# Eight counted and eight gathered tiles per pair in the second layer of a two-layer graph network

**Trace summary.** How to read it: one execution, slowest core, us unless ns; L and a number is a source line. 1 busy time by engine, 2 the same in 40 slices (tenths; PEclk the granted TensorE clock), 3 DMA queues, 4 the chain that set the end, 5 groups by cost and what they waited for, 6 DMA issues and landing times.

```text
span 3354.3 us, 77646 instructions
## 1 busy us (share of the span) xinstructions
PE 2608.7 (78%) x21047; PEld 1959.6 (58%) x21048; DVE 2609.9 (78%) x5245; ACT 2078.1 (62%) x4551; POOL 2462.8 (73%) x2495
## 2 busy tenths in 40 slices
PE   5777777777777777777777777588888888888889
PEld 4555555555555555555555557366666666666668
DVE  7888888888888888888888887767777777767762
ACT  4666666666666666666666662467777777767762
POOL 7777777777777777777777776577777777777771
PEclk9999999999999999999999996699999999999996
DMA  3111111111111111111111110111111111111110
GB/s 96 28 27 28 29 27 27 27 29 27 27 27 27 29 27 27 28 28 29 27 27 28 29 27 16 32 21 21 20 20 20 21 20 20 21 20 21 21 20 24
DMA packets 195324, 89.83 MB, mean 27 GB/s; under 512 B 128399, under 2 KB 192752, under 8 KB 194800
## 3 DMA queue, kind: packets, MB, share of 16 engines
q0 software_dynamic: 78400, 47.52, 9.7%
q1 hardware_dynamic: 116754, 40.76, 5.0%
HBM read 82.44 MB, written 5.63 MB: 26 GB/s over the span
## 4 chain that ended last, share of the span: by engine, by line
POOL 28%; issue 27%; DVE 14%; DMA 12%; PE 11%; ACT 3%; DVEq 2%; POOLq 2%; ACTq 1%; SPq 0%
POOL z_split L425 18%; POOL z_split L511 10%; DMA z_split<-table,idx_last 6%; DMA z_split<-table,idx 6%; DVE space_edges L1089 5%; PE win_bank L690 4%; DVE space_edges L1082 3%; ACT space_keys L597 2%; PE banks L702 2%; PE last_bank L799 2%; PE banks L827 2%; DVE space_edges L1074 1%; POOLq L489 1%; DVEq L1037 1%; DVEq L995 1%
## 5 line engine op out<-in xcount | busy, mean ns | idle before, releaser
L425 POOL DMA_INDIRECT z_split<-table,idx x1568 | 1498.7, 956 | 506.4 <-issue 472.7
L511 POOL DMA_INDIRECT z_split<-table,idx x784 | 788.6, 1006 | 258.4 <-issue 226.2
L757 PE MATMUL banks<-w_sb,space_edges 128*128 128x256 f32 x3136 | 758.0, 394 | 265.7 <-DVE space_edges L1089 262.8
L757 PEld LDWEIGHTS banks<-w_sb,space_edges 128*128 128x128 f32 x3136 | 573.5, 192 | 424.4 <-ACT space_edges L574 175.5
L597 ACT ACTIVATE space_keys<-z_split,sh 128x24 f32<-128x24 f32 x1568 | 343.0, 301 | 747.0 <-DMA z_split<-table,idx 747.0
L827 PE MATMUL banks<-space_keys,is_part 128*128 128x462 bf16 x2058 | 536.3, 371 | 43.6 <-DVE space_keys L1228 29.3
L690 PE MATMUL win_bank<-onehot,space_keys 128*32 128x128 f32 x3136 | 380.3, 275 | 234.3 <-issue 222.8
L644 ACT ACTIVATE space_nodes<-banks 128x1386 bf16<-128x1386 f32 (+1 forms) x343 | 411.5, 1224 | 173.2 <-PE banks L827 168.1
L644 ACT ACTIVATE space_edges<-banks 128x1386 bf16<-128x1386 f32 (+1 forms) x343 | 409.5, 1223 | 173.5 <-PE banks L827 168.5
L690 PEld LDWEIGHTS win_bank<-onehot,space_keys 128*32 128x32 f32 x3136 | 327.5, 110 | 322.6 <-issue 322.1
L582 ACT ACTIVATE space_edges<-neg_iota,neg_loc 128x128 f32<-128x128 f32 x1568 | 477.5, 392 | 0.4 <-DVE fallback_rows L986 0.4
(11 more groups left out here) (147 smaller groups left out, 2575.9 us busy)
## 6 DMA issues: line engine op xcount, KB each, us to landing
z_split<-table,idx POOLq DMA_INDIRECT x2352
space_keys<-in_edge_t SPq DMA_DIRECT2D x196, 128.0 KB, 2.1
idx<-in_src SPq DMA_DIRECT2D x294, 4.0 KB
sh<-in_sh SPq DMA_DIRECT2D x196, 16.0 KB
table<-h_split SPq DMA_DIRECT2D x6, 384.0 KB, 2.3
x_nm<-in_x SPq DMA_DIRECT2D x1, 1568.0 KB, 6.9
table<-space_nodes SPq DMA_DIRECT2D x1, 1568.0 KB, 5.1
idx_last<-in_src_last SPq DMA_DIRECT2D x98, 0.5 KB
```

Of the source, the lines that this page charges most:

```text
L425: pool.indirect_dma_start(out=z[j][:, t, :], out_offset=None, in_=table_dram, in_offset=bass.IndirectOffsetOnAxis(ap=idx[j][:, t:t + 1], a ...
L511: pool.indirect_dma_start(out=z_split[u][:, t, :], out_offset=None, in_=table_2, in_offset=bass.IndirectOffsetOnAxis(ap=idx[u][:, t:t + 1] ...
L757: mm = pe.matmul(w_ps[q][:, t, :], hid[q][:, t * P:(t + 1) * P], w2_sb[:, :], start=True, stop=True)
```

**Old kernel.**

- time, median of 3 runs: 3364.67 us (3355.2 to 3367.03)
- profiled execution, span: 3354.3 us, 77,646 instructions
- busy PE / PEld: 2608.7 us (78%) / 1959.6 us (58%)
- busy DVE / ACT / POOL: 2609.9 us (78%) / 2078.1 us (62%) / 2462.8 us (73%)
- chain that ended last, by engine: POOL 28%, issue 27%, DVE 14%, DMA 12%, PE 11%, ACT 3%

**Reference program.**

```python
edge_index = jnp.stack([src, dst])
h = jnp.maximum(_layernorm(x, axis=-1), 0.0)
x = x + _L0_gnn_ref(h, edge_index, edge_attr_4, edge_attr_32, ...)
h = jnp.maximum(_layernorm(x, axis=-1), 0.0)
# second layer, _L1_gnn_ref(h, eps, src, dst):
neigh = jax.ops.segment_sum(feat[edge_src], edge_dst, num_segments=feat.shape[0])
x = x + ((1.0 + eps) * feat + neigh)
```

**Modification.** All eight tiles of the second group are counted, and the late ninth gather goes, with its index load, its one-hot and its matmul. The span of a counted tile falls from 14 to 12 target nodes, so a tile has 1,188 keys (3 x 396) instead of 1,386 (3 x 462). ACT alone takes the counts out of PSUM; DVE did the third bank of tiles 1 and 4. With eight tiles per pair the bank and buffer numbers repeat from pair to pair, and the loops of PE and DVE hold two pairs instead of four. The gathers no longer wait for the counted window.

```diff
-SPAN = 14
+SPAN = 12
-CTILES = TILES - 1
+CTILES = TILES
-OUT_DVE = (1, 4)
...
 # POOL
-                pool.wait_ge(s_idx[1][u], 16 * (2 * n + 1))
+                pool.wait_ge(s_idx[1][u], 16 * (n + 1))
...
-            def gather_last(u):
-                pool.indirect_dma_start(
-                    out=z_split[u][:, TILES, :], out_offset=None, in_=table_2,
-                    in_offset=bass.IndirectOffsetOnAxis(ap=idx_last[u][:, 0:1], axis=0),
-                ).then_inc(s_z[1][u], 16)
...
                     pool.wait_ge(s_win[1], 2 * n + u - 1)
                     pool.sem_inc(s_started, 1)
-                    pool.wait_ge(s_counted_win, 2 * n + u - 3)
-                    pool.sem_inc(s_started, 1)
                     gather_pair(n, u)
-                    gather_last(u)
...
 # ACT
-                    b = 2 if t in OUT_DVE else 3
                     act.wait_ge(s_counts_mm, CTILES * i + t + 1)
                     act.activation(
-                        counts[u][:, 0:b * SLOTS_BANK, t, :].rearrange("p (b s) n -> p b s n", b=b),
-                        counts_ps[(u + t) % 2][:, 0:b, 0:BANK_KEYS].rearrange("p b (s n) -> p b s n", n=SPAN),
+                        counts[u][:, :, t, :].rearrange("p (b s) n -> p b s n", b=3),
+                        counts_ps[t % 2][:, :, 0:BANK_KEYS].rearrange("p b (s n) -> p b s n", n=SPAN),
                         ACT.Copy).then_inc(s_counts_out, 1)
...
 # PE
-                pe.matmul(counted_win_ps, counted_sb[u][:, :], place[u][:, :], start=True, stop=False)
-                pe.matmul(counted_win_ps, z_split[u][:, TILES, :], onehot_2[u][:, TILES, :],
-                          start=False, stop=True).then_inc(s_counted_win, 1)
+                pe.matmul(counted_win_ps, counted_sb[u][:, :], place[u][:, :], start=True, stop=True)\
+                  .then_inc(s_counted_win, 1)
...
-                        pe.wait_ge(s_z[1][u], 16 * ((TILES + 1) * n + TILES))
+                        pe.wait_ge(s_z[1][u], 16 * TILES * (n + 1))
...
-            for i in range(6):
-                second_layer(i, i // 2, i % 2, i % 4)
-            with pe.Fori(1, (PAIRS - 2) // 4) as m:
-                for k in range(2, 6):
-                    second_layer(4 * m + k, 2 * m + k // 2, k % 2, k % 4)
+            for i in range(4):
+                second_layer(i, i // 2, i % 2)
+            with pe.Fori(2, PAIRS // 2) as n:
+                for u in range(2):
+                    second_layer(2 * n + u, n, u)
...
 # DVE
-                dve.tensor_scalar(onehot_2[u][:, TILES, :], iota_part[:, :], last_loc[:, bass.ds(i - 2, 1)],
-                                  None, ALU.is_equal).then_inc(s_place, 1)
...
-                    if t - 1 in OUT_DVE:
-                        if old and t - 1 == OUT_DVE[0]:
-                            dve.wait_ge(s_counted, i - 1)
-                        counts_out(tile - 1, u, t - 1)
...
-            with dve.Fori(1, (PAIRS - 2) // 4) as m:
-                for k in range(2, 6):
-                    second_layer(4 * m + k, k % 2, k % 4)
+            with dve.Fori(2, PAIRS // 2) as n:
+                for u in range(2):
+                    second_layer(2 * n + u, u)
```

More of the change, by code:

```diff
@@ L74, with build @@
 PIECES = [SLOTS * t // CTILES for t in range(CTILES + 1)]
-def build(nc, x, src, src_last, src_counted, dst_counted, dst_groups, dst_tiles, edge_t, sh, w1, b1, w2, b2, si0, si1, eps, out):
+def build(nc, x, src, src_counted, dst_counted, dst_groups, dst_tiles, edge_t, sh, w1, b1, w2, b2, si0, si1, eps, out):
     table_1 = nc.dram_tensor("table_1", (NODES, D), F32).ap()
@@ L168, in build @@
         place = [sb(f"place{u}", [SPREAD, WIN]) for u in range(2)]
-        z_split = [sb(f"z_split{u}", [P, TILES + 1, SPLIT], BF16) for u in range(2)]
+        z_split = [sb(f"z_split{u}", [P, TILES, SPLIT], BF16) for u in range(2)]
         z_fallback = sb("z_fallback", [P, TILES, SPLIT], BF16)
-        idx_last = [sb(f"idx_last{u}", [P, 1], I32) for u in range(2)]
-        last_loc = sb("last_loc", [P, PAIRS])
         idx_fallback = sb("idx_fallback", [P, TILES], I32)
@@ L184, in build @@
         msg = [in_keys(TILES, D) for j in range(2)]
-        onehot_2 = [oh[:, :, :].rearrange("p t n -> p (t n)")[:, 0:(TILES + 1) * WIN // 2].bitcast(BF16)
+        onehot_2 = [oh[:, :, :].rearrange("p t n -> p (t n)")[:, 0:TILES * WIN // 2].bitcast(BF16)
                     .rearrange("p (t n) -> p t n", n=WIN) for oh in onehot]
@@ L294, in build @@
         s_counts_out = sem("s_counts_out")
-        s_counts_dve = sem("s_counts_dve")
         s_counted = sem("s_counted")
@@ L362, in _ @@
                              h_split[:, a:b, :]).then_inc(s_table[1], 16)
-            def last_tile(n, u):
-                sp.dma_start(idx_last[u][:, :], src_last[2 * n + u - 2, :, :])\
-                  .then_inc(s_idx[1][u], 16)
             with sp.Fori(1, PAIRS // 2) as n:
                 for u in range(2):
-                    sp.wait_ge(s_z[1][u], 16 * ((TILES + 1) * n - 1))
+                    sp.wait_ge(s_z[1][u], 16 * TILES * n)
                     sp.dma_start(idx[u][:, :], src[4 * n + 2 * u, :, :]).then_inc(s_idx[1][u], 16)
[L374 to L377, removed]
             for c in range(CHUNKS):
@@ L473, in _ @@
             pool.tensor_scalar(keys, keys, -1.0, None, ALU.add).then_inc(s_keys, 1)
[L474 to L481, removed]
             pool.wait_ge(s_nm[0], CHUNKS)
@@ L525, in _ @@
                 gather_pair(i // 2, i % 2)
-                if i >= 2:
-                    gather_last(i % 2)
                 fallback(i)
@@ L794, in counted_sums @@
                     pe.wait_ge(s_counts_out, CTILES * i)
-                    pe.wait_ge(s_counts_dve, len(OUT_DVE) * i)
                     if not isinstance(i, int) or i >= 2:
@@ L807, in counted_window, with second_layer @@
                 pe.wait_ge(s_counted_sb, i - 1)
-                pe.wait_ge(s_place, 2 * (i - 1))
-                pe.matmul(counted_win_ps, counted_sb[u][:, :], place[u][:, :], start=True, stop=False)
-                pe.matmul(counted_win_ps, z_split[u][:, TILES, :], onehot_2[u][:, TILES, :],
-                          start=False, stop=True).then_inc(s_counted_win, 1)
-            def second_layer(i, n, u, r):
+                pe.wait_ge(s_place, i - 1)
+                pe.matmul(counted_win_ps, counted_sb[u][:, :], place[u][:, :], start=True, stop=True)\
+                  .then_inc(s_counted_win, 1)
+            def second_layer(i, n, u):
                 for t in range(CTILES):
-                    tile, b4 = CTILES * i + t, (CTILES * r + t) % KEYED
+                    tile, b4 = CTILES * i + t, t % KEYED
                     if t == 0:
@@ L822, in second_layer @@
                         pe.wait_ge(s_counts_out, tile - 1)
-                        if (t - 2) % CTILES in OUT_DVE:
-                            pe.wait_ge(s_counts_dve, len(OUT_DVE) * (i - (t < 2))
-                                       + OUT_DVE.index((t - 2) % CTILES) + 1)
                     for b in range(3):
-                        mm = pe.matmul(counts_ps[(u + t) % 2][:, b, 0:BANK_KEYS], is_part[b4][:, :],
+                        mm = pe.matmul(counts_ps[t % 2][:, b, 0:BANK_KEYS], is_part[b4][:, :],
                                        is_key[b4][:, b * BANK_KEYS:(b + 1) * BANK_KEYS],
@@ L859, in _ @@
                 pe.wait_ge(s_counted_acc, i - 2)
-                pe.wait_ge(s_z[1][i % 2], 16 * (TILES + 1) * (PAIRS // 2))
                 counted_window(i, i % 2)
@@ L1216, in one_hot, with keyed @@
                     ALU.is_equal).then_inc(s_onehot[1], 1)
-            def keyed(i, t, r):
+            def keyed(i, t):
                 if t >= CTILES:
-                    i, t, r = i + 1, t - CTILES, (r + 1) % 4
-                tile, b4, column_of = CTILES * i + t, (CTILES * r + t) % KEYED, TILES * i + t
+                    i, t = i + 1, t - CTILES
+                tile, b4, column_of = CTILES * i + t, t % KEYED, TILES * i + t
                 if not (isinstance(i, int) and tile < KEYED):
@@ L1229, in keyed @@
                                   None, ALU.is_equal).then_inc(s_keyed, 1)
[L1231 to L1237, removed]
             def place_counted(i, u):
@@ L1262, in base_of, with second_layer @@
                 return dve.value_load(table[0:1, i, j:j + 1], min_val=0, max_val=NODES - 1)
-            def second_layer(i, u, r):
+            def second_layer(i, u):
                 old = not isinstance(i, int) or i >= 2
                 for t in range(CTILES):
-                    tile = CTILES * i + t
-                    keyed(i, t + AHEAD, r)
+                    keyed(i, t + AHEAD)
                     if t < TILES // 2:
@@ L1302, in second_layer @@
                         counted_base = base_of(i - 2, 1)
-            dve.wait_ge(s_keys, 2)
+            dve.wait_ge(s_keys, 1)
             dve.wait_ge(s_column, 1)
@@ L1308, in _ @@
             for t in range(AHEAD):
-                keyed(0, t, 0)
```

(14 more changed lines are left out.)

**After the run.** Change in run time: -3.0%.

The changed kernel took 3259.1 us (median of four runs, 3256.03 to 3260.36); beside it the kernel before took 3359.93 us (3350.59 to 3367.03). The ratio is 0.9698, with a 95% interval of 0.9674 to 0.9722: 3.0% faster, about 101 us. The predicted 3,265 us was 6 us away.

What follows compares the result with a forecast made beforehand. GpSimd's gathers were taken as the bound; with 10.5 us per pair by them and 11.0 at worst, it took 10.8, 1.0 us less for some 96 pairs plus a few at the end: 3,265 us, range 3,215 to 3,320.

Steps and rivals of the forecast that it cites:

- POOL paces the kernel before: Second layer: GpSimd's nine back-to-back gathers set the time, some 11.8 us per pair; TensorE waits 1.40 us for the ninth.
- POOL alone would give 10.5 us per pair: Second layer after the change: eight gathers at 1.31 us each, so 10.5 us per pair by GpSimd alone.
- the loop of PE and ACT would come next: Second layer: TensorE and ScalarE's loop becomes the next limit, about 10.6 us per pair, 11.0 at worst with VectorE's turns.
- On TensorE that about cancels: TensorE's counting: one more tile per pair, each with 1,188 keys for 1,386, leaves its work about equal.
- the 10.1 us from which the sum started: TensorE and ScalarE's loop: a plain pair of 11.5 us less TensorE's 1.40 us wait before the window.
- Part of the 0.7 us shows: ScalarE's evictions: eight whole ones at 1.13 us, 9.0 us for 8.3; part of the added 0.7 us lengthens the pair.
- About 0.4 us per pair: TensorE and VectorE's loop turning every two pairs instead of four: about 0.4 us per pair in that chain.
- The way to end slower: ScalarE's waits stay on top of 9.3 us of work: 12.2 us per pair, about 3,400 us; chance of slower 0.04.

**Why the prediction was right in its time, and wrong about what comes next.**

The main cause: in the second layer POOL's indirect gathers, one after another, set the time of a pair, and the change takes one of nine away by counting that tile on PE and ACT, which had time to spare. The stretch from the first to the last gather fell from 1163.9 us (882 gathers, 1.320 us each) to 1062.65 us (784, 1.355 us each), 101.2 us, and the span by 95.7 us. Putting a ninth gather back into the changed kernel, which then fetches rows that nothing reads, brought the time to 3356.4 us, beside 3362.75 us for the kernel before. Taking the ninth gather out of the kernel before, with its index load, one-hot and matmul and with nothing counted in its place, gave 3247.3 us.

**That POOL paces the kernel before** was right: 11.8 us per pair from nine gathers of 1.31 us, with PE standing 1.40 us before its window sums until the late rows had landed. The nine-gather stretch confirms it at 1163.9 us / 98 = 11.9 us.

**That POOL alone would give 10.5 us per pair** had the right mechanism and missed a little in size. The price of a gather was taken as fixed, at 1.31 us. Over the whole stretch of the kernel before it was 1.320 us, and with the change it rose by 0.036 us, 28 us over 784 gathers, so that a pair takes 10.8 us. Of the 28 us, 21 are longer gathers (mean 1.038 us after, 1.012 us before over all 882) and about 10 are six gaps of 1.9 to 2.0 us in POOL's issue, which the kernel before does not have in this layer; less 2.7 us that the kernel before waited ahead of its last gather. A gather that starts while DVE compares the keys is often held: with the comparison cut from 1,188 columns to 24 in nearly all pairs the gathers took 0.949 us on average and the kernel 3188.1 us. How many comparisons there are does not decide it alone: with eight of them and nine gathers per pair the mean gather was 1.018 us busy, with seven and eight 1.023, with eight and eight 1.038. That the moments at which they meet make the difference is likely by the traces (the last section has them), and no run varied the moments alone. The Trainium skill says on the page "GPSIMD Engine Reference", in "Key points", that GpSimd shares its SBUF interfaces with VectorE and contends with VectorE's instructions in a two-port mode or with two SBUF inputs. This case agrees as far as the comparison goes: 0.089 us per gather goes with it. No run here shows which mode the comparison used.

**That the loop of PE and ACT would come next, at 10.6 to 11.0 us per pair,** was the step that failed. In this loop PE counts a tile into one of two groups of PSUM banks while ACT empties the other. The predicted 10.8 us per pair was a point between POOL's 10.5 and this loop's 11.0, and its agreement with the measured 10.8 is luck: the first was too low and the second not in play. With seven gathers instead of eight the changed kernel took 3139.4 us, 9.6 us per pair. There PE no longer waited for rows, and POOL waited for PE's windows instead. So the loop takes 9.6 to 9.7 us by itself, and about 1.1 us per pair of slack lies between it and POOL. Three terms were too large:

- "On TensorE that about cancels", for one more but smaller tile. PE's share of a tile fell by more than that. In the kernel before, and then in the kernel after, two tiles' count matmuls start 1.23 and 1.04 us apart:

```profile
2711.65 0.75 PE L827 MATMUL banks<-space_keys,is_part 128*128 128x462 bf16 x3
...
2712.88 0.75 PE L827 MATMUL banks<-space_keys,is_part 128*128 128x462 bf16 x3
```

```profile
2720.98 0.67 PE L783 MATMUL banks<-space_keys,is_part 128*128 128x396 bf16 x3
...
2722.02 0.67 PE L783 MATMUL banks<-space_keys,is_part 128*128 128x396 bf16 x3
```

At these distances eight tiles take PE 8.3 us, and seven took 8.6. So even the 10.1 us from which the sum started, a pair of the kernel before less its 1.40 us wait, was too much for a loop that takes 9.6 to 9.7.
- "Part of the 0.7 us shows", for ACT's whole evictions. An eviction of 1,188 elements does cost about what was estimated, 1.165 us in the groups and 1.08 back to back (4.32 us for four), where 1.13 was forecast. But ACT's work filled time in which it had waited for PE: its wait behind a window is 0.55 us with seven gathers, and was 2.25 us before.
- "About 0.4 us per pair" for the turn of the shorter loops. The cost of a turn was carried over from loops of four pairs, 2.13 us on DVE and a 0.71 us wait on PE. In loops of two pairs the turn is nearly gone, as DVE's timeline after shows:

```profile
2723.84 0.28 DVE L1190 TENSOR_SCALAR place<-iota_part,column 96x128 f32<-96x128 f16 x1
2724.28 0.25 DVE L1181 TENSOR_SCALAR is_part<-iota_part,src_part 128x128 bf16<-128x128 f16 x1 [0.17 <-issue]
```

The queues that fetch instructions point to the reason. Of the kernel before, in packets, MB and share of 16 engines' span:

```profile
q14 instruction: 150, 1.23, 0.1%
q8 instruction: 20, 0.33, 0.0%
```

and of the kernel after:

```profile
q8 instruction: 15, 0.25, 0.0%
q14 instruction: 15, 0.12, 0.0%
```

The loops of four pairs fetch their instructions anew at the turns; those of two pairs hardly do. The kernel before without its late gather, which keeps the four-pair loops, shows the 150 and 20 again, and all runs with two-pair loops the 15 and 15. The Trainium skill, on the page "Runtime: NRT & Kernel Launch" in "Instruction fetch mechanics", has it that a taken branch whose target lies outside the sequencer's small window of pages waits for a fetch; the packets and the 2.13 us agree with that. None of this moved the time here, since POOL paced either way.

**The way to end slower,** ACT's waits staying as they were on top of more work, 12.2 us per pair, did not come: a pair took 10.8 us. ACT's waits for PE were mostly PE's wait for rows passed on. ACT's idle time that PE ended, in the emptying of the banks, was 336.6 us before, 202.2 us after and 84.4 us with seven gathers.

**What to carry to other kernels.**

When an engine paces a loop, take what it issues as the unit: count the instructions, time the stretch between the first and the last, and price the change by the stretch and not by the busy mean alone. Before giving the next engine's chain a price, take from it the waits that only pass on the pace-setter's lateness, here PE's 1.40 us and most of ACT's 2.25 us, and scale each of its pieces for the change, those that shrink too. A cost per turn of a loop belongs to the length of that loop's body and does not carry over to a shorter one.

**What the runs showed of the hardware.**

- An indirect gather of 128 rows costs POOL 0.94 us undisturbed and 1.25 us from start to start. In the changed kernel 28% take over 1.1 us, up to 1.7, and 95% of these started during DVE's key comparison; with that comparison cut to 24 columns 1.4% take so long. What an engine with 30% idle time runs can so cost 71 us elsewhere.
- The moment of the start decides most of it. In the five kernels with the whole comparison (0.53 to 0.62 us each on average), 518 gathers between 2200 and 3120 us started with 0.2 to 0.5 us of a comparison still to run, and 517 of them took over 1.0 us; of 232 that started with more than that still to run, 4 did. With the comparison cut to 24 columns it was none of 48. The start is not all: with seven and with nine gathers per pair only 60% and 56% of the gathers over 1.1 us started during a comparison. All the others over 1.1 us, in all five kernels, had one running 0.9 us after their start.
- The price of a gather therefore differs between kernels that fetch the same way, from start to start and over the whole stretch: 1.267 us (short comparison), 1.320 (before), 1.323 (nine gathers), 1.339 (before without the late gather), 1.355 (after).
- Six gaps of 1.9 to 2.0 us in POOL's issue, about 152 us apart, occur in the changed kernel's second layer, one after every 112 gathers. The other kernels with seven or eight gathers per pair have six of 1.7 to 2.15 us each, also after every 112. The two with nine have none there. In the first layer all six kernels have them, again after every 112 gathers. What they are was not tried.
